# First layer's scan: y sum begun on TensorE with the skip term or the other direction's y, and copied out by ScalarE

### Which function is being tuned?

```python
def selective_scan(u, delta, A, Bs, Cs, Dp):      # u: b, 4 directions, 128 channels, 4096 positions
    def step(h, inp):
        u_t, d_t, B_t, C_t = inp
        dA = jnp.exp(d_t[..., None] * A)           # A: 16 states
        h = dA * h + (d_t * u_t)[..., None] * B_t[:, :, None, :]
        return (h, jnp.einsum('bkdn,bkn->bkd', h, C_t))
    _, ys = lax.scan(step, h0, (uT, dT, BT, CT))
    return jnp.moveaxis(ys, 0, -1) + Dp[None, :, :, None] * u     # the skip term
...
out_y = selective_scan(xs, delta, A, Bsx, Csx, Ds.reshape(K, DI))
inv_y = out_y[:, 2:4, :, ::-1]
...
y = out_y[:, 0] + inv_y[:, 0] + wh_y + invwh_y    # the four directions, in the same order of positions
```

### What was edited?

The PSUM sum of a piece no longer opens with the first product. TensorE opens it with two matmuls: for directions 0 and 1 the input u times a diagonal matrix of the skip factors, for their reverses the y kept before times the identity. All 16 products are then added to it. The copy out of PSUM has nothing to add any more; it moves from VectorE to ScalarE, into the same step of the loop. The diagonal matrices are made once, when the layer's weights are prepared.

```diff
+        ds_diag = sb("ds_diag", [C, 2, C])
...
-                dve.tensor_tensor(ds_sum[:, :], ds[:, 0:2], ds[:, 2:4], ALU.add)
+                dve.tensor_tensor(ds_sum[:, :], ds[:, 0:2], ds[:, 2:4], ALU.add).then_inc(st["ds_summed"], 1)
+                dve.wait_ge(st["ds_summed"], 1)
+                for k in range(2):
+                    dve.tensor_scalar(ds_diag[:, k, :], ident[:, :], ds_sum[:, k:k + 1], None, ALU.mult)
...
+            def kept_y(g):
+                k, at = pieces[g]
+                return (y_row if k % 2 == 0 else y_col)[:, at:at + T]
...
+                    def begin_y(g):
+
+                        k = pieces[g][0]
+                        if g >= 1:
+                            pe.wait_ge(st["y_kept"], g)
+                        for j in range(2):
+                            if k < 2:
+                                pe.matmul(y_ps[:, j, :], ds_diag[:, k, :], src(g, j * BANK, BANK),
+                                          start=True, stop=False)
+                            else:
+                                pe.matmul(y_ps[:, j, :], ident[:, :], kept_y(g)[:, half_of(j)],
+                                          start=True, stop=False)
+
                     def sum_y(s):
                         g, n = s // N, s % N
+                        if n == 0:
+                            begin_y(g)
                         pe.wait_ge(st["prod_done"], s + 1)
-                        if n == 0 and g >= 1:
-                            pe.wait_ge(st["y_kept"], g)
                         for j in range(2):
                             last = pe.matmul(y_ps[:, j, :], ident[:, :], prod[:, s % PROD_BUFS, half_of(j)],
-                                             start=(n == 0), stop=(n == N - 1))
+                                             start=False, stop=(n == N - 1))
                         last.then_inc(st["y_done"], 1)
...
+                    def keep_y(g):
+                        act.wait_ge(st["y_done"], N * (g + 1))
+                        act.activation(kept_y(g), flat(y_ps), ACT.Copy).then_inc(st["y_kept"], 1)
...
                         if s >= 1:
                             carry_on(s - 1)
+                        if n == KEEP_AT and g >= 1:
+                            keep_y(g - 1)
...
                     carry_on(S - 1)
+                    keep_y(G - 1)
...
-                    def keep_y(g):
-
-                        k, at = pieces[g]
-                        y = (y_row if k % 2 == 0 else y_col)[:, at:at + T]
-                        dve.wait_ge(st["y_done"], N * (g + 1))
-                        if k < 2:
-                            dve.scalar_tensor_tensor(y, src(g), ds_sum[:, k:k + 1], flat(y_ps), ALU.mult, ALU.add)\
-                               .then_inc(st["y_kept"], 1)
-                        else:
-                            dve.tensor_tensor(y, y, flat(y_ps), ALU.add).then_inc(st["y_kept"], 1)
-
...
-                        if n == KEEP_AT and g >= 1:
-                            keep_y(g - 1)
...
-                    keep_y(G - 1)
```

More of the change, by code:

```diff
@@ L290, in window @@
             return pad[:, i * ROWS + dy:i * ROWS + dy + ROWS, dx:dx + W]
-        st = Stage(nc, "l0w", ["loaded", "prep", "comb"])
+        st = Stage(nc, "l0w", ["loaded", "prep", "comb", "ds_summed"])
         loads = [(ident, A["ident"]), (gavg, A["gavg"]), (centre64, A["centre64"]), (avg64, A["avg64"]),
```

### What did one profiled run look like?

The page is one execution under the profiler, slowest core; times in us unless marked ns, Lnnn a source line. Parts: engine busy times, 40 slices in busy tenths (PEclk is TensorE's granted clock), DMA queues, the critical chain, the costliest instruction groups (busy, mean ns, idle before and its releaser), DMA issues. The chain is left out here.

```text
span 11821.2 us, 127103 instructions
## 1 busy us (share of the span) xinstructions
PE 9697.8 (82%) x40424; PEld 4940.6 (42%) x40424; DVE 8726.5 (74%) x6806; ACT 6307.3 (53%) x12188; POOL 7101.7 (60%) x3732
## 2 busy tenths in 40 slices
PE   7887887788787788788778878777798988979997
PEld 3443443343343344344334334322333333329997
DVE  6996996898899699699699789855585766661112
ACT  4775774776676477577377577655343433330000
POOL 3994993897797399499289689700273645540000
PEclk8998998899999899899899999888898989889998
DMA  3664663564565366466366466500232232320001
GB/s 122 216 212 141 216 212 111 205 212 168 189 214 192 124 213 214 144 216 214 103 209 215 154 204 216 185 15 28 74 95 86 80 100 81 99 94 3 2 2 58
DMA packets 519464, 1665.85 MB, mean 141 GB/s; under 512 B 72976, under 2 KB 110832, under 8 KB 517368
## 3 DMA queue, kind: packets, MB, share of 16 engines
q1 hardware_dynamic: 463448, 1505.83, 37.6%
q0 software_dynamic: 55296, 151.07, 4.3%
HBM read 1542.11 MB, written 114.31 MB: 140 GB/s over the span
## 5 line engine op out<-in xcount | busy, mean ns | idle before, releaser
L1025 POOL TENSOR_TENSOR s_prod<-s_hs,s_cs 128x1024 f32<-128x1024 f32 x2048 | 4777.2, 2368 | 224.1 <-PE p_banks L829 139.4
L829 PE MATMUL p_banks<-s_prod,s_ident 128*128 128x512 f32 x8192 | 3878.5, 611 | 6.4 <-POOL s_prod L1025 6.0
L1712 POOL DMA_INDIRECT s_corners<-corner_table,s_index x1152 | 1176.9, 1022 | 1723.8 <-issue 1200.4
L829 PEld LDWEIGHTS p_banks<-s_prod,s_ident 128*128 128x128 f32 x8192 | 1551.4, 198 | 1538.4 <-issue 1432.6
L884 ACT ACTIVATE p_banks<-s_work,s_a_neg 128x1024 f32<-128x1024 f32 x1408 | 1563.5, 1110 | 905.3 <-DVE s_hs L999 893.9
L999 DVE TENSOR_TENSOR_SCAN s_hs<-p_banks,s_carry,s_dbu 128x1024 f32<-128x1024 f32 x768 | 1781.9, 2339 | 0.0
L906 ACT ACTIVATE s_gate<-s_gate,s_b_cols 128x128 f32<-128x128 f32 x5120 | 1616.2, 386 | 0.3
L1017 POOL TENSOR_TENSOR s_dbu_pool<-s_dbu_pool,s_work 128x1024 f32<-128x1024 f32 x384 | 907.7, 2364 | 764.3 <-DVE s_work L976 764.3
L960 DVE TENSOR_TENSOR s_dbu<-s_work,p_banks 128x1024 f32<-128x1024 f32 x1024 | 1228.4, 1200 | 47.1 <-PE p_banks L771 46.4
L999 DVE TENSOR_TENSOR_SCAN s_hs<-s_gate,s_carry,p_banks 128x1024 f32<-128x1024 f32 x480 | 1125.6, 2345 | 34.8 <-issue 31.4
L771 PE MATMUL p_banks<-s_split,s_select 96*128 96x512 bf16 x2048 | 650.3, 400 | 560.0 <-DVE s_work L950 479.9
(11 more groups left out here) (256 smaller groups left out, 12279.5 us busy)
## 6 DMA issues: line engine op xcount, KB each, us to landing
s_cs<-bc_rows SPq DMA_DIRECT2D x2048, 512.0 KB, 4.4
s_dbu_pool<-bc_rows SPq DMA_DIRECT2D x384, 512.0 KB
s_split<-bc_parts SPq DMA_DIRECT2D x384, 64.0 KB, 3.5
s_x<-x_after_layer SPq DMA_DIRECT2D x48, 512.0 KB, 5.9
s_corners<-corner_table,s_index POOLq DMA_INDIRECT x1152
corner_table<-s_corners SPq DMA_DIRECT2D x8, 2178.0 KB
s_u<-x SPq DMA_DIRECT2D x32, 512.0 KB, 5.9
gate_kept<-s_gate SPq DMA_DIRECT2D x32, 512.0 KB, 2.6
```

The lines of the kernel that those rows point to most:

```text
L829: last = pe.matmul(y_ps[:, j, :], ident[:, :], prod[:, s % PROD_BUFS, half_of(j)], start=(n == 0), stop=(n == N - 1))
L1025: pool.tensor_tensor(prod[:, s % PROD_BUFS, :], hs[:, s % STATES, :], cs[:, s % C_BUFS, :], ALU.mult)\
L1712: pool.indirect_dma_start(out=corners[:, t % CORNER_BUFS, k, :], out_offset=None, in_=table[:, :], in_offset=bass.IndirectOffsetOnAxis(ap= ...
```

### What were the times without the change?

| | |
|---|---|
| median of three runs | 11828.84 us (11821.43 to 11835.87) |
| the profiled execution's own time | 11822.86 us |
| its span | 11821.2 us |
| mean granted TensorE clock | 0.913 |
| busy over the whole span | PE 82%, DVE 74%, ACT 53%, POOL 60% |
| GpSimd's products (L1025) | 2048 of 2368 ns; 224.1 us idle before them, 139.4 of it until a sum on TensorE (L829) |
| sums on TensorE (L829) | 8192 records for 4096 matmuls, mean 611 ns |
| VectorE's scans (L999) | 2048, mean 2273 to 2345 ns |
| VectorE's y copies (L969, L972) | 128, means 1201 and 1259 ns |
| ScalarE's copy of 128x1024 out of PSUM (L896) | 128 of 1023 ns |

### What happened to the run time?

The edit hardly moved the run time (+0.17%).

The changed kernel takes 11849.18 us (median of 20 runs, 11842.51 to 11857.05), the kernel before 11828.98 us in as many: ratio 1.0017, 95% interval 1.001 to 1.0024. It is 20 us or 0.17% slower: a small loss, but a real one, since the interval lies wholly above 1.

A forecast was written before the change was run, and what follows sets the result against it. A loop through GpSimd, VectorE and TensorE was taken to bound the scans, down to GpSimd's 46.36 us per piece. Saving 0.78 us at 120 boundaries gives 94 us, in most pieces some 65 net: 11,765 us, range 11,690 to 11,895.

The forecast's parts named there:

- A loop sets the pace: First layer's scans: GpSimd waits 0.78 us for TensorE's first sum, behind VectorE's y copy; gains stop at GpSimd's 46.36 us.
- ScalarE's copy comes in time: Piece boundary: ScalarE's y copy, about 1.02 us, should be done just before TensorE needs it.
- VectorE gives back 1.11 us, TensorE's matmuls cost 1.72: Loop at each piece: y copy off VectorE saves 1.11 us; four matmul records add 1.72; alone, the loop grows 0.61.
- The idle time before that stretch falls from 3.71 to about 2.6 us: TensorE before the first sum: idle falls to about 2.6 us; if the clock then holds, eight records take 3.44 us.
- If the clock held, 94 us less: Scan pieces: GpSimd's 0.78 us wait disappears at 120 boundaries, 94 us less; expected in most pieces, some 65 us net.
- If the clock fell, 73 us more: Strongest way to slower (slower 0.28): extra matmuls lengthen each piece by 0.61 us, 73 us in all, time 11,900 us.

### Why was the prediction wrong?

The forecast was 11,765 us, some 65 less than before; measured were 20 more, inside the stated range of 11,690 to 11,895 but the other way. The main cause of the outcome: the copy's move off VectorE is worth 146 us by itself, and the two matmuls that replace its additions take it all back, because they stand ahead of the first product's sum, for which GpSimd waits, and because TensorE runs part of this stretch at the lower clock. Without the matmuls the kernel took 11683.84 us; with the same matmuls behind the first two sums 11686.66 us; with them in place but TensorE's idle time before them filled, so that the clock held, 11710.37 us; as changed, 11849.18 us; with the matmuls added and the copy kept on VectorE, 12056.76 us. The kernel before took 11828.98 us beside the changed one and 11829.88 us beside the other four. Moving the matmuls or holding the clock, either alone, ends the wait.

A boundary below is the place where the second to the fifteenth piece of a scan stage opens its y sum, 112 in the 8 stages; the stretch there runs from the start of VectorE's softplus sum to GpSimd's waiting product.

Point by point:

- *A loop sets the pace: GpSimd waits for the first sum of a piece on TensorE, which waits for VectorE's softplus sum behind its y copy, and the loop pays only down to GpSimd's own 46.4 us.* Right. In the three kernels in which that wait is gone (the matmuls left out, put behind, or the idle time filled), a piece takes 46.36 to 46.39 us.
- *ScalarE's copy comes in time.* Right: in the changed kernel it ended 1.55 us before TensorE reached the matmuls that need it in the piece shown, and at least 0.71 us before at every boundary.
- *VectorE gives back 1.11 us, TensorE's matmuls cost 1.72.* Near: the softplus sum came 1.24 us earlier against GpSimd's products, and the stretch from it to GpSimd's release became 1.51 us longer.
- *The idle time before that stretch falls from 3.71 to about 2.6 us, so that the clock holds in most pieces.* This is the step that failed. The idle time fell as forecast, to 2.60 to 2.71 us, but the clock was lowered at 112 of 112 boundaries, against 95 of 112 before; in sum the time at the lower clock in this stretch fell only from 444 to 382 us. A shorter idle time was taken for a safe one without a row that showed it. The part that the clock plays was there to be read: in the kernel before, GpSimd waited at exactly the 95 boundaries with a lowered clock and at none of the other 17. When TensorE was kept busy through those 2.6 us with matmuls that add zeros, the clock held at 112 of 112, and the time came to 11710.37 us. So the condition was the right one and was not met.
- *If the clock held, 94 us less.* The mechanism was right and the size too small: with the clock held 120 us were gained, and 143 with the matmuls behind the sums. The 0.78 us of one piece stood for all of them, at 120 boundaries; the mean wait over 112 was 1.16 us, and a piece took 47.56 us and not 47.14.
- *If the clock fell, 73 us more.* The direction was right; the scan stages grew by 45 us: 0.28 us at 112 boundaries, and 1.7 us in each stage's first piece, where VectorE had no copy to give up. The rest went elsewhere: the eight output stages, whose code is the same, became 2.1 us shorter each, with a granted clock of 0.95 instead of 0.85.

The Trainium skill, TensorE: Matmul & The Clock Gate, in the section Why this matters for your kernels, advises to leave no idle gaps above a limit between bursts of matmuls if the throughput is not to drop in mid-kernel. The trace agrees in kind: a stretch after 2.61 us of idle time had 0.76 of the clock, the filled one 1.00. That gap is shorter than the section's limit; here the measurement decides.

What stays open: why the clock was lowered at every boundary of the changed kernel, but only at 71 and 66 of 112 in the two that leave the matmuls out or put them behind, whose idle time there is the same 2.6 to 2.7 us. The traces show this much: in the changed kernel the clock fell at nearly the same place of every piece, 1.0 to 2.1 us after the start of the softplus sum and at most 0.23 us from its place in the piece before; in the other two it fell anywhere from 0.7 to 2.7 us after it, and its place moved by up to 2 us from one boundary to the next.

Not run: the kernel before with its idle time filled. Since GpSimd did not wait at its 17 boundaries with a full clock, filling alone may be worth up to 130 us (an estimate: the mean wait of 1.16 us at 112 boundaries). How much of the 120 us that the changed kernel gained with filled idle time needs the change is therefore not shown.

### What carries over to other kernels?

Work moved off a busy engine is paid where it lands: ask whether the new place lies ahead of the result that another engine is waiting for, and if an accumulation has no fixed order, put the late or costly terms behind the one that frees a buffer. Here the same two matmuls cost 165 us in one place of the program (11849.18 against 11683.84 us without them) and 3 in another. Where TensorE idles shortly before a burst that others wait for, price the burst at the lower clock unless a row shows that it holds, and read the wait at many boundaries before multiplying one of them.

### What did the hardware show that was not expected?

- After 2.60 to 2.71 us of idle time TensorE ran part of the next burst at the lower clock at 112 of 112 boundaries of the changed kernel, but only at 71 and 66 of 112 in two others with the same idle time. At the boundary shown, two 96x512 bf16 matmuls took 1.04 instead of 0.60 us together. The four records of the added matmuls took 2.45 us in the mean instead of 1.88, and 2.80 where VectorE's copy was kept and the idle time was 3.71 to 3.89 us.
- Adding work made it faster: three matmuls that add zeros, 2.74 us per boundary, shortened the kernel by 139 us, with a granted clock of 1.00 over a whole piece where it had been 0.96.
- A stage that the change does not touch moved with the clock: the output stage shrank from 34.1 to 32.0 us, from its first y sum to the start of its last result, with a granted clock of 0.95 instead of 0.85.
